# The calls ahead of a six-layer stack put into a new order, with set-up pieces made calls of their own

## The edit

The masks, row phases and row sines become calls of their own (two for one); the text mask's load gets its own semaphore; the sum of the powers (`power_j`) is waited for by `kernel_rows` itself, since it now comes after `row_i`; and the lists of GpSimd, TensorE, ScalarE and VectorE ahead of the loop are put into another order. No arithmetic instruction is added or taken away.

```diff
-N_SETUP, N_FIRST, N_CONST = 3, 5, 10
+N_SETUP, N_FIRST, N_CONST = 3, 4, 10
...
+            sp.dma_start(ident[:], a["ident"]).then_inc(ld_first, 16)
             sp.dma_start(vm8[:], a["vmask"]).then_inc(ld_first, 16)
-            sp.dma_start(ident[:], a["ident"]).then_inc(ld_first, 16)
...
-            sp.dma_start(tm8[:], a["tmask"]).then_inc(ld_first, 16)
+            sp.dma_start(tm8[:], a["tmask"]).then_inc(ld_text, 16)
...
# GpSimd
+            def row_sines_scaled():
+
+                pool.wait_ge(SA.sem, SA.at("sin_i_sin", 0))
+                pool.tensor_tensor(sQ, sQ, sQc, ALU.mult).then_inc(SG.sem, SG.step("sin_i_mag"))
...
             x0_root(0)
+            wave_turned()
+            row_sines_scaled()
+            row_sines()
+            x0_root(1)
             x0_film_root(0)
-            wave_turned()
-            x0_root(1)
-            row_sines()
...
             f0_affine(1)
+            layer_tables(0, 0)
+            f0_out_root(1)
+            layer_tables(0, 1)
+            f0_out_affine(1)
+            route_root(1)
             context_spread(0)
-            f0_out_root(1)
-            f0_out_affine(1)
-            layer_tables(0, 0)
-            layer_tables(0, 1)
-            route_root(1)
             x1_root(0)
+            context_spread(1)
             x1_probs(0)
-            layer_tables(1, 0)
-            context_spread(1)
...
             root_of_variance(0)
-            turned(1, 1, 0)
+            layer_tables(1, 0)
+            layer_tables(1, 1)
             probs(1, 2)
-            layer_tables(1, 1)
...
# TensorE
             def kernel_rows():
 
+                pe.wait_ge(SV.sem, SV.at("power_j", 0))
                 pe.wait_ge(SV.sem, SV.at("row_i", 0))
...
+            x0_values(0)
+            x0_values_film(0)
+            x0_values(1)
             x0_turned(0)
-            x0_values(0)
             x0_keys(0)
             x0_queries(0)
-            x0_values_film(0)
+            x0_values_film(1)
             x0_scores(0)
+            kernel_rows()
             x0_turned(1)
             x0_keys(1)
             x0_queries(1)
-            kernel_rows()
-            x0_values(1)
+            kernel_placed()
             x0_scores(1)
-            kernel_placed()
-            x0_values_film(1)
+            x0_mean_turned(0)
             kernel_transformed()
-            x0_mean_turned(0)
             x0_film(0)
             conv_forward(0)
             conv_back(0)
+            f0_turned(0)
+            f0_up(0)
             x0_mean_turned(1)
             x0_film(1)
-            f0_turned(0)
-            f0_up(0)
             f0_down(0)
             conv_forward(1)
             conv_back(1)
-            context(0)
             route_turned(0)
-            route_logits(0)
             expert_up(0, 0)
             expert_up(0, 1)
+            route_logits(0)
+            expert_down(0, 0)
             f0_turned(1)
-            expert_down(0, 0)
+            expert_up(0, 2)
+            context(0)
+            route_weights_turned(0)
             f0_up(1)
...
# ScalarE
             step_sizes()
+            row_magnitudes()
             magnitude()
             wave_phases()
-            row_phases()
-            row_magnitudes()
+            row_cos_phases()
+            row_sin_phases()
             wave_magnitudes()
             step_phases_turned()
+            x0_values_out(0)
+            x0_values_film_out(0)
+            row_cos_phases_turned()
+            row_sin_phases_turned()
             x0_turned_out(0)
-            x0_values_out(0)
+            x0_values_out(1)
             x0_queries_out(0)
-            row_phases_turned()
+            wave_phases_turned()
             x0_scores_out(0)
-            wave_phases_turned()
...
# VectorE
             x0_in(1)
+            text_masked()
+            rows_summed()
             x0_top(0, 0)
             x0_top(0, 1)
             wave_powers()
             x0_top(0, 2)
             x0_centre(1)
-            rows_summed()
-            x0_keys_spread(1)
+            kernel_rows_out()
+            x0_film_in(0)
+            bands()
             x0_top(0, 3)
             x0_maximum_off(0)
+            x0_keys_spread(1)
+            x0_film_centre(0)
+            kernel_placed_out()
             x0_weights(0)
-            x0_film_centre(0)
-            kernel_rows_out()
-            kernel_placed_out()
             x0_top(1, 0)
...
             conv(0)
+            f0_in(0)
+            x0_film_in(1)
+            f0_centre(0)
             x0_weights(1)
-            f0_in(0)
-            f0_centre(0)
-            x0_film_in(1)
...
             expert_acc(1, 1)
+            x1_softmax(0)
             expert_acc(1, 2)
-            x1_softmax(0)
```

More of the change, by code:

```diff
@@ L108 @@
 SETUP = [
[L109 to L113, removed]
+    "dta_re", "dta_im", "turns", "context_mask", "cos_turns", "cos_whole", "cos_frac", "sin_turns", "sin_whole", "sin_frac", "wave_j_whole", "cos_i_whole",
+    "cos_i_frac", "sin_i_whole", "sin_i_frac", "a_rr", "a_ii", "a_abs2", "a_inv", "scale", "e_re", "e_im", "e_re_less_1", "c_e_rr", "c_e_ii", "num_re", "c_e_ri",
+    "c_e_ir", "num_im", "n_a_rr", "n_a_ii", "dc_re_num", "dc_re", "n_a_ir", "n_a_ri", "dc_im_num", "dc_im", "row_cos_0", "row_cos", "row_sin_0", "row_sin",
+    "cos_i_mag", "row_i_cos", "text_mask", "row_i", "power_j", "rows", "skip", "identb", "band", "turned", "f_cos", "f_sin", "f_half", "f_flip",
 ]
@@ L348, in flamingo @@
         ld_setup, ld_first, ld_rows, ldc = sem("setup_constants_loaded"), sem("first_constants_loaded"), sem("row_constants_loaded"), sem("constants_loaded")
-        ld_film = sem("film_constants_loaded")
+        ld_film, ld_text = sem("film_constants_loaded"), sem("text_mask_loaded")
         s_w = [sem("w_even"), sem("w_odd")]
@@ L469, in flamingo @@
         SG = steps("setup_pool", ["wave_j_frac", "sin_i_mag", "row_i_sin"])
-        SA = steps("setup_act", ["dt", "gates", "mag", "wave_j", "cos_i", "sin_i", "mag_i", "mag_j", "cos", "sin", "cos_i_sin", "sin_i_sin", "wave_j_sin"])
+        SA = steps("setup_act", ["dt", "gates", "mag_i", "mag", "wave_j", "cos_i", "sin_i", "mag_j", "cos", "sin", "cos_i_sin", "sin_i_sin", "wave_j_sin"])
         SP = steps("setup_pe", ["rows", "place", "KF"])
@@ L562, in wave_turned @@
                 pool.tensor_tensor(sT1, sT1, sT2, ALU.subtract).then_inc(SG.sem, SG.step("wave_j_frac"))
+            def row_sines_scaled():
+                pool.wait_ge(SA.sem, SA.at("sin_i_sin", 0))
+                pool.tensor_tensor(sQ, sQ, sQc, ALU.mult).then_inc(SG.sem, SG.step("sin_i_mag"))
             def row_sines():
-                pool.wait_ge(SA.sem, SA.at("sin_i_sin", 0))
                 pool.wait_ge(SV.sem, SV.at("row_sin", 0))
-                pool.tensor_tensor(sQ, sQ, sQc, ALU.mult).then_inc(SG.sem, SG.step("sin_i_mag"))
                 pool.wait_ge(SG.sem, SG.at("sin_i_mag", 0))
@@ L695, in _ @@
             turned(0, 1, 1)
+            x1_probs(1)
             turned(0, 1, 0)
-            x1_probs(1)
             x1_out_root(1)
@@ L701, in _ @@
             probs(0, 0)
+            probs(0, 3)
             turned(1, 0, 0)
-            probs(0, 3)
             turned(1, 1, 1)
+            turned(1, 0, 1)
             attended_kept(0)
-            turned(1, 0, 1)
+            turned(1, 1, 0)
             root_of_variance(0)
-            turned(1, 1, 0)
+            layer_tables(1, 0)
+            layer_tables(1, 1)
             probs(1, 2)
-            layer_tables(1, 1)
+            later_tables(0)
             probs(1, 1)
@@ L715, in _ @@
             turned(2, 0, 1)
+            turned(2, 1, 1)
+            later_tables(1)
             attended_kept(1)
-            later_tables(0)
             root_of_variance(1)
-            turned(2, 1, 1)
             turned(2, 1, 0)
-            later_tables(1)
             later_tables(2)
@@ L1156, in _ @@
             conv_back(1)
-            context(0)
             route_turned(0)
-            route_logits(0)
             expert_up(0, 0)
             expert_up(0, 1)
+            route_logits(0)
+            expert_down(0, 0)
             f0_turned(1)
-            expert_down(0, 0)
+            expert_up(0, 2)
+            context(0)
+            route_weights_turned(0)
             f0_up(1)
-            route_weights_turned(0)
-            expert_up(0, 2)
             route_bias(0)
@@ L1179, in _ @@
             expert_down(0, 6)
+            context(1)
+            expert_down(0, 7)
             route_turned(1)
-            expert_down(0, 7)
             expert_up(1, 0)
             expert_up(1, 1)
-            context(1)
+            x1_turned(0)
             route_logits(1)
-            x1_turned(0)
             x1_queries(0)
@@ L1189, in _ @@
             x1_scores(0)
+            expert_down(1, 0)
             route_weights_turned(1)
-            expert_down(1, 0)
+            route_bias(1)
             expert_up(1, 3)
-            route_bias(1)
+            expert_down(1, 1)
             expert_up(1, 4)
```

(88 more changed lines are left out.)

## The program it belongs to

```python
x = x + tanh(g_xattn[0]) * L0_xattn(layernorm(x), ctx, text_mask, vision_mask)
x = x + tanh(g_ffn[0])   * L0_ffn(layernorm(x))          # 8 experts, best 2 of each token
x = x + tanh(g_xattn[1]) * L1_xattn(layernorm(x), ctx)   # 16 heads of 8
x = x + tanh(g_ffn[1])   * L1_ffn(layernorm(x))          # 6 layers of local attention and gated FFN

# inside L0_xattn
scores = where(vision_mask, Q K^T / sqrt(32), -inf)
topv, topi = top_k(scores, 32); attn = scatter(softmax(topv))
c_t = (attn.mean(heads) @ V) * text_mask
x = layernorm(x_text) * (1 + mod_gate * scale_in) + mod_gate * shift_in
# s4d: a convolution over the tokens, its kernel K built from log_dt, A and C
powers = exp(dt * A * arange(L)); K = 2 * einsum(dC, powers).real
y = irfft(rfft(x) * rfft(K)) + x * D_skip
# film on the way out, an FFN with gelu (W1, W2), and layernorms around it
```

## Where the time went without the edit

| what | value |
|---|---|
| median of the timed runs | 468.45 us |
| the profiled execution, slowest core | span 464.2 us |
| TensorE (PE) busy | 360.8 us, 78% |
| VectorE (DVE) busy | 291.1 us, 63% |
| ScalarE (ACT) busy | 259.8 us, 56% |
| GpSimd (POOL) busy | 180.7 us, 39% |
| chain that ended last, by engine | PE 50%, issue 20%, ACT 10%, POOL 10%, DVE 8% |
| spans of the eight cores | 462.0 to 464.2 us |

### One profiled run, no edit

One profiled execution on the slowest core, in us unless ns is written; L12 is line 12 of the kernel. 1 busy time (PEld: TensorE's weight loads), 2 busy tenths in 40 slices (PEclk: granted clock), 3 DMA queues, 4 the chain that ended last, 5 costly groups with the idle time before them and its releaser, 6 DMA issues.

```text
span 464.2 us, 10423 instructions; the slowest of 8 cores (462.0 to 464.2 us)
## 1 busy us (share of the span) xinstructions
PE 360.8 (78%) x3788; PEld 293.2 (63%) x3788; DVE 291.1 (63%) x744; ACT 259.8 (56%) x808; POOL 180.7 (39%) x191
## 2 busy tenths in 40 slices
PE   0041964598978688988898989898989899898784
PEld 0020832598776467876776777786777777677563
DVE  0888677534646878685757676666666666666612
ACT  5923111165753437584848584848576666666660
POOL 0028001335062405277545454453635162525330
PEclk9999999999999799999999999999999999999976
DMA  6996000000004100000700060005200330000000
GB/s 131 307 331 230 3 1 0 0 1 3 0 2 159 74 4 0 2 1 3 232 2 1 1 222 14 1 1 166 70 1 1 112 123 2 1 2 1 1 1 13
DMA packets 4310, 25.81 MB, mean 56 GB/s; under 512 B 955, under 2 KB 2212, under 8 KB 3236
## 3 DMA queue, kind: packets, MB, share of 16 engines
q1 hardware_dynamic: 4260, 25.14, 16.9%
HBM read 25.01 MB, written 0.13 MB: 54 GB/s over the span
## 4 chain that ended last, share of the span: by engine, by line
PE 50%; issue 20%; ACT 10%; POOL 10%; DVE 8%; DMA 1%; POOLq 0%; SPq 0%; DVEq 0%; ACTq 0%
PE pD L1107 5%; PE pA L1007 5%; PE pD L1100 4%; ACT arena L1321 4%; PE pC L1053 4%; POOL arena L644 3%; POOL arena L639 3%; PE pC L1046 3%; DVE arena L1637 3%; PE pC L1071 3%; PE pC L1062 2%; PE pD L983 2%; PE pC L1079 2%; PE pD L1032 2%; PE pD L990 2%
## 5 line engine op out<-in xcount | busy, mean ns | idle before, releaser
L644 POOL TENSOR_TENSOR arena<-arena,rsum 128x512 f32<-128x512 f32 x48 | 49.6, 1042 | 93.7 <-DVE rsum L1714 93.6
L1637 DVE TENSOR_TENSOR arena<-pC,tables 128x1024 f32<-128x1024 f32 x48 | 58.6, 1224 | 19.0 <-ACT arena L1314 18.8
L639 POOL TENSOR_TENSOR arena<-arena 128x512 f32<-128x512 f32 x48 | 60.9, 1273 | 12.7 <-DVE arena L1637 12.7
L1046 PE MATMUL pC<-xsT,WL 128*128 128x128 f32 x384 | 50.4, 280 | 10.7 <-DVE arena L1637 9.0
L1046 PEld LDWEIGHTS pC<-xsT,WL 128*128 128x128 f32 x384 | 45.6, 191 | 15.5 <-issue 14.8
L1321 ACT ACTIVATE arena<-pB,nm 128x128 f32<-128x128 f32 x96 | 34.9, 413 | 2.1 <-DVE nm L1702 2.0
L1321 ACT ACTIVATE arena<-pA,nm 128x128 f32<-128x128 f32 x96 | 34.3, 394 | 0.0
L1283 ACT COPY arena<-pC 128x512 f32<-128x512 f32 x24 | 14.1, 586 | 34.9 <-PE pC L1053 34.9
L1314 ACT ACTIVATE arena<-pC 128x512 f32<-128x512 f32 x48 | 30.6, 640 | 4.4 <-PE pC L1046 3.7
L1702 DVE TENSOR_REDUCE nm<-pB 128x4 f32<-128x512 f32 x24 | 16.4, 686 | 24.1 <-PE pB L1007 24.1
L1053 PE MATMUL pC<-WL,xsT 128*128 128x512 f32 x48 | 26.2, 628 | 3.8 <-DVE arena L1637 3.8
(11 more groups left out here) (322 smaller groups left out, 973.8 us busy)
## 6 DMA issues: line engine op xcount, KB each, us to landing
WL<-w_l SPq DMA_DIRECT2D x6, 2624.0 KB, 10.6
arena<-mw SPq DMA_DIRECT2D x1, 2048.0 KB, 14.7
WL<-mw SPq DMA_DIRECT2D x1, 2048.0 KB, 21.5
W<-w SPq DMA_DIRECT2D x1, 972.0 KB
R<-r SPq DMA_DIRECT2D x1, 840.0 KB, 11.4
W<-w SPq DMA_DIRECT2D x1, 568.0 KB, 12.6
rope_sb<-rope SPq DMA_DIRECT2D x1, 384.0 KB
B<-l_b SPq DMA_DIRECT2D x1, 384.0 KB
```

What stands on the lines that cost most here:

```text
L639: pool.tensor_tensor(r[:, 4 * x + 1 + half, :], r[:, 4 * x + 1 + half, :], r[:, 4 * x + 3 * (1 - half), :], ALU.add).then_inc(done[f"{name ...
L644: pool.tensor_tensor(prob[:, 4 * g:4 * g + 4, :], prob[:, 4 * g:4 * g + 4, :], rsum[:, in_group(g)].unsqueeze(2).to_broadcast([T, 4, T]), ...
L1046: ins = pe.matmul(bank[name][:, 128 * c:128 * c + 128], weight(n, W_QKV + x * INNER + 512 * half + 128 * c, 128), xsT[:], start=True, stop ...
L1637: dve.tensor_tensor(out_, src, tab, ALU.mult).then_inc(done[f"{name}m{b}"], 1)
```

## On the chip

Change in run time: +1.0%.

The kernel after takes 472.43 us (median of 4 runs, 471.43 to 472.64), the kernel before on the same chip 467.86 us. The ratio is 1.0101, with a 95% interval of 1.0077 to 1.0125: about 4.6 us slower. Some executions of a few kernels took up to 505 us, with a lower granted clock on the cores of a die; medians and ratios here are over the others. The profiled spans are 469.7 and 464.2 us. The loss lies ahead of the stack: its first transpose starts at 148.00 us, and at 143.24 in the kernel before, 4.8 us of the 5.5 us between the spans. VectorE's first products start at almost the same time in both, at 6.26 us and at 6.12.

A forecast was written before the change was run, and what follows sets the result against it. Waits between ordered lists, and TensorE during the experts, were taken to bound the first 143 us, with no engine full. Gains of 0.7 + 0.8 + 2.6 = 4.1 us took 468.45 to 464.3 us, between 459.0 and 469.5.

The forecast's parts named there:

- the set-up finished early: Convolution set-up: GpSimd's subtraction early, row sum before first maxima, powers last, done at 42.0 us; kernel's rows some 4 us earlier.
- The first term: Convolution set-up: rows some 4 us earlier, 2.3 us counted at item 0's convolution, 0.7 us kept as item 1 is held back.
- The context's matmuls: TensorE ahead of the router's transpose: context matmuls leave that place, the first part 0.68 us, about 0.8 us gained in all.
- Item 1's router: GpSimd: layer 0's tables (3.64 us) no longer delay item 1's router root but stand around the FFN's root; 2.6 us gained.
- The other side: VectorE's new waits, for the rows' copy and the softmax, cost 3 us net: 471.5 us; chance of slower 0.13.

## Review

### Why the prediction was wrong

**The main cause of the loss.** The kernel became slower by 4.6 us because the new order runs GpSimd's three large set-up instructions (a subtraction of 128x2048 and two products of 128x1024) beside VectorE instructions that also read two operands in SBUF, and the two exclude each other. VectorE's instructions stood 8.0 us behind them (4.80, 2.79 and 2.87 us where 0.62, 0.62 and 1.23 us are the work). With these three cut to one of 128 channels, the kernel after took 465.46 us (ratio to the kernel before 0.9968, and not 1.0101) and the kernel before 465.66 us (0.9976): the cut gives 6.2 us in the one and 1.1 us in the other, and the two orders are then equal within the measurement. The other way round, the kernel before with only GpSimd's subtraction moved to its new early place, and nothing left out, took 469.38 us against 467.36.

**The step that failed: the set-up finished early.** The prediction let GpSimd subtract the waves' whole turns early, took this (5.24 us) to be free there, and put the end of the powers, VectorE's product of 128x2048 on which the kernel's rows then wait, at 42.0 us. They ended at 48.58. Without the exclusion the step holds: with the cut they ended at 41.07, and item 0's convolution started 3.1 us ahead of the kernel before with the same cut (68.09 and 71.18), where I had counted 2.3 us. Before the change the same subtraction ran from 32.83 to 38.07 us. Until 33.71 it stood itself behind a product of VectorE, and from there on it ran beside instructions that don't mind it (a product with an operand in PSUM, norms, maxima, replacements). Its late place cost ScalarE a wait of 1.92 us, but moving it away from there made the kernel slower.

**The first term, 0.7 us kept.** The prediction had the kernel's rows 4 us earlier, counted 2.3 us of that at item 0's convolution and kept 0.7 us for the end. Measured, item 0's convolution started at 75.59 us and not at 72.31, and the first router's transpose at 97.03 and not at 92.89. So a gain of 0.7 us was a loss of 4.1 us there. Even with the cut, the 4.4 us won at the copy of the rows shrank to 3.1 us at the convolution and 1.9 us at the stack.

**The context's matmuls, 0.8 us.** The prediction counted this for taking them from the place right ahead of the first router's transpose. Right in mechanism. With the late part of the order (from behind the second item's convolution to the stack) put back, the first router's transpose was 2.54 us behind the matmul that starts the second convolution's way back, and 1.98 us with the new order: 0.6 us, not 0.8.

**Item 1's router, 2.6 us.** GpSimd's tables of layer 0 (3.64 us) were no longer to hold up the root of item 1's router norm. The gain did not come. In the kernel before the root's input was ready at 111.20 us and the root began at 113.45, so no more than about 2.2 us were there to gain. Half of the tables (1.82 us) was put between the FFN's root and the products that follow from it, where only some 0.5 us was a wait: they came 2.35 us behind the root and not 1.08. So the router's root followed the FFN's by 4.70 us and not 5.56, and 0.9 us was gained. Then the router's centring took 1.86 us and not 0.35, behind GpSimd's spreading of the context. From item 1's FFN root on GpSimd to the end of that centring the kernel before takes 6.6 us (107.89 to 114.48) and the kernel after 7.6 us (112.75 to 120.33). With the late part of the order put back, the whole took 472.02 us and not 472.43, so it was no further loss either.

**The other side, as I gave it.** As the way to a slower kernel I named VectorE's new waits, for the copy of the rows and for a softmax ahead of an expert's sum, and 471.5 us for them. The direction came true, the mechanism did not, so that 471.5 lies near 472.43 us is luck. The first wait was there, 5.05 us, but filling 2.0 us of it with work that stood behind it left the time at 472.75 us, because a wait of 1.79 us for TensorE's placing opened instead. The softmax was back in its old place in the run with the late order put back, which took 472.02 us.

**The rule behind it.** The rule that I left out is one that the Trainium skill states, in "SBUF — State Buffer", section "SBUF: two separate sides": GpSimd and VectorE share a pair of ports, which is "an exclusive lock, not a bandwidth split", held for a whole instruction by whichever starts first; VectorE takes part with two SBUF inputs or in a two-port mode. By that rule, the trace agrees: VectorE's pair ended 0.48 us behind GpSimd's subtraction (25.34 and 24.86).

What stays open is a remainder. With the cut the new order is 1.9 us ahead at the start of the stack in the traces, and only 0.4 us ahead by the timed ratios (0.9968 and 0.9976, each known to 0.7 us either way). Part of that is which execution was traced: the one of the new order took 463.47 us, the shortest of its eight, whose median is 465.46; the one of the old order took 465.02 us, and its median is 465.66. Over all these executions the slowest core's span is 463.1 and 463.7 us in the mean, 0.6 us apart. Why the lead of 4.4 us at the copy of the rows shrinks to that, no run took apart.

### What to carry to other kernels

When a call is moved on GpSimd or VectorE, look at what the other of the two runs in the new place, not only at who waits for it: a subtraction of 5 us on GpSimd cost VectorE 4 us here without any wait in the profile. Compare the mean time of one instruction form with its neighbours of the same form, and the busy time of the engine with that of the kernel before. In this kernel large GpSimd products cost nothing beside VectorE work that reads PSUM, or beside norms and maxima. A long VectorE instruction is not yet a loss, though: those late in this kernel went away without a change in the time. Before counting a gain from filling a wait, ask what the next wait behind it is for.

### What the runs showed of the hardware

- The exclusion of GpSimd and VectorE holds in both directions. In the kernel after, the GpSimd product of 128x1024 at 36.32 takes 3.01 us while VectorE's product runs until 37.50; from there it is 1.83 us. In the kernel before with one call moved, the same product runs beside VectorE's maxima and takes 1.96 us.
- One tensor operand in SBUF is enough for some instructions. Two `tensor_scalar` of 128x128 took 4.79 us and not 0.49 beside a GpSimd subtraction of 4.55 us, and a cast of 128x8 took 2.11 us and not 0.17 beside a GpSimd product of 2.27 us. By the Trainium skill, "Advanced Engine Details and Errata", section "VectorE Performance Modes", both forms have a mode that uses two read ports when source and destination are in SBUF; the trace agrees in that both stood.
- Others don't mind. In the kernel before, beside GpSimd's subtraction from 32.83 to 38.07 us, four maxima instructions (MAX8) of 128x77 took 0.66 us and a product with one operand in PSUM 0.48 us, as elsewhere:

```profile
33.74 0.48 DVE L1765 TENSOR_TENSOR tables<-pB,W 128x308 f32<-128x308 f32 x1
...
36.21 0.66 DVE L1772 MAX8 tables<-tables 128x8 f32<-128x77 f32 x4 [1.39 <-ACT tables L1354]
```
